# The seam between two layer stages of an eight-core kernel: a layer normalisation moves from the end of one stage into the next, a last sum goes to the general path, and a clearing of buffers waits

**Profiler page.** One profiled execution on the slowest core, in us unless ns is written; L12 is line 12 of the kernel. 1 busy time (PEld: TensorE's weight loads), 2 busy tenths in 40 slices (PEclk: granted clock), 3 DMA queues, 4 the chain that ended last, 5 costly groups with the idle time before them and its releaser, 6 DMA issues. The chain is left out here.

```text
span 481.2 us, 8494 instructions; the slowest of 8 cores (467.1 to 481.2 us)
## 1 busy us (share of the span) xinstructions
PE 410.6 (85%) x2819; PEld 261.3 (54%) x2819; DVE 332.6 (69%) x889; ACT 310.9 (65%) x725; POOL 180.8 (38%) x194
## 2 busy tenths in 40 slices
PE   4979678898998999888378859999999779999994
PEld 2558334343666666656134635366666426777772
DVE  3697385859577878788484445688882439889873
ACT  5398855666464728274633656499992649888882
POOL 3238423030230706070291012447300148887830
PEclk9696889999999999999878889989999988888886
DMA  8756481000000000000078603743000045000000
GB/s 207 210 157 203 146 240 23 2 0 2 0 1 1 1 1 0 1 2 0 2 174 248 241 1 82 180 92 89 3 2 0 23 125 116 3 1 2 1 2 23
DMA packets 15025, 31.39 MB, mean 65 GB/s; under 512 B 4884, under 2 KB 9316, under 8 KB 14180
## 3 DMA queue, kind: packets, MB, share of 16 engines
q1 hardware_dynamic: 14980, 30.82, 23.5%
HBM read 28.84 MB, written 1.97 MB: 64 GB/s over the span
## 5 line engine op out<-in xcount | busy, mean ns | idle before, releaser
L1682 ACT ACTIVATE l_sc<-l_sc,l_nmax 128x512 f32<-128x512 f32 (+3 forms) x128 | 81.1, 636 | 14.7 <-DVE l_nmax L1747 14.3
L1747 DVE CUSTOM_DVE_ANT_0 l_sc<-bank,l_gb 128x512 f32<-128x512 f32 (+3 forms) x128 | 72.2, 584 | 15.2 <-PE bank L1622 14.7
L1629 PE MATMUL bank<-ident,l_sc 128*128 128x128 f32 x416 | 74.8, 300 | 4.2 <-ACT l_sc L1682 3.2
L1629 PEld LDWEIGHTS bank<-ident,l_sc 128*128 128x128 f32 x416 | 55.6, 152 | 23.4 <-ACT l_sc L1682 14.6
L1715 POOL TENSOR_TENSOR l_gb<-l_position_bias,l_gate 128x512 f32<-128x512 f32 x56 | 58.5, 1062 | 14.7 <-DVE l_nmax L1747 14.7
L1622 PE MATMUL bank<-k_stack,q_stack 96*128 96x512 bf16 (+3 forms) x128 | 46.6, 374 | 0.8 <-DMA k_stack<-l_parts_dram_k 0.8
L869 POOL TENSOR_TENSOR l_lda_upto<-l_upto,l_lda 128x512 f32<-128x512 f32 x16 | 16.1, 1039 | 72.7 <-DVE l_lda L1015 72.7
L1609 DVE COPY l_PT<-bank 128x512 f32<-128x512 f32 (+3 forms) x64 | 37.6, 587 | 3.9 <-PE bank L1629 3.3
L689 PE MATMUL bank<-l_xe,l_position_bias 128*128 128x512 f32 x64 | 33.4, 652 | 3.6 <-PEq L43 3.6
L1639 PE MATMUL bank<-l_PT,l_vm 128*32 128x128 f32 x832 | 32.5, 297 | 0.9 <-DVE l_PT L1609 0.9
L1607 ACT ACTIVATE l_PT<-bank 128x512 f32<-128x512 f32 (+3 forms) x64 | 32.0, 500 | 0.0
(11 more groups left out here) (392 smaller groups left out, 918.0 us busy)
## 6 DMA issues: line engine op xcount, KB each, us to landing
l_position_bias<-l_bias_rows_dram SPq DMA_DIRECT2D x16, 448.0 KB, 5.6
l_position_bias<-in_w SPq DMA_DIRECT2D x2, 2048.0 KB
l_xe<-moe_pick SPq DMA_DIRECT2D x1, 2048.0 KB, 10.9
l_position_bias<-moe_coef SPq DMA_DIRECT2D x1, 2048.0 KB, 10.7
l_share<-l_share_dram SPq DMA_DIRECT2D x4, 512.0 KB, 6.8
q_stack<-l_parts_dram_q SPq DMA_DIRECT2D x2, 864.0 KB
k_stack<-l_parts_dram_k SPq DMA_DIRECT2D x6, 288.0 KB
l_parts_dram_q<-l_parts SPq DMA_DIRECT2D x6, 128.0 KB, 1.8
```

What stands on the lines that cost most here:

```text
L1629: last = pe.transpose(ps[TURN_BANKS[n % NTURN]][:, j * P:(j + 1) * P], sc[:, n % RING_TILES, j * P:(j + 1) * P], mem["ident"][:, :])
L1682: act.activation(sc[:, n % RING_TILES, 0:k], sc[:, n % RING_TILES, 0:k], ACT.Exp, scale=-1.0, bias=nmax[:, n:n + 1], accum_out=rsum[:, i, ...
L1747: dve.tensor_tensor_reduce(sc[:, n % RING_TILES, 0:k], mem["ps"][SCORE_BANKS[n % NBUF]][:, 0:k], b, 1.0, 3e38, ALU.add, ALU.min, nmax[:, n ...
```

**Starting point.**

| what | value |
|---|---|
| time, median of 3 runs (lowest to highest) | 482.82 us (481.04 to 484.04) |
| the profiled execution's own time, and its span on core 3 | 483.0 us, 481.2 us |
| spans of the eight cores | 467.1 to 481.2 us |
| busy share: TensorE, VectorE, ScalarE, GpSimd | 85%, 69%, 65%, 38% |
| granted TensorE clock, core 3, 231 to 234 us / 239 to 243 us / 245 to 247 us / 247 to 249 us | 1.00 / 0.50 / 0.62 / 1.00 |
| TensorE busy, core 3, 234 to 243 us | 0.00 us of 9.00 us |
| the normalisation, core 3: first Ln (L70) starts, last product (L78) starts | 233.43 us, 235.20 us |
| butterfly scaling (L197), 128x129 f32 on VectorE, 8 of them | 481 to 1903 ns each |
| butterfly multiply and add (L200), 128x129 f32 on VectorE, 8 of them | 335 to 342 ns each |
| clearing one piece of a stack (L1534), 32x2048 bf16 on GpSimd, 8 of them, from 239.58 us to 254.20 us | q_stack: 1797 to 1958 ns each |

**Computes.**

```python
xn = _layernorm(x, axis=-1)
s = _L0_attn_ref(xn, ...)            # recurrence: step t reads y of step t-1 through W_rxbc, W_rdt
g = _silu(_L0_ffn_ref(xn, ...))      # eight experts
x = x + s * g
xn = _layernorm(x, axis=-1)          # the normalisation that the change moves
s = _L1_attn_ref(xn, ...)            # causal softmax(Q K^T) V
g = _silu(_L1_ffn_ref(xn, ...))      # three cycles of:
#   tf = coupling_net(out); out = out + coupling(gf, tf) * twist(out),  gf from the mean of xn over the sequence
x = x + s * g
...
def _layernorm(x, axis=-1, eps=1e-05):
    m = jnp.mean(x, axis=axis, keepdims=True)
    v = jnp.var(x, axis=axis, keepdims=True)
    return (x - m) / jnp.sqrt(v + eps)
```

**Modification.**

- The layer-0 stage now does only the centring, the squares and the mean of squares of the normalisation; the reciprocal root (Ln and Exp on ScalarE) and the product (VectorE) are done at the head of layer 1's stage, half by half. TensorE's first layer of the coupling network waits for them, and so does the reduction to `gm`, which moves behind the small scalings of constants.
- The last increment is no longer copied to `Yb` by ScalarE and added to `Y` by GpSimd at the end of the recurrence; a stage of its own, `last_sum`, does both before each pass of the loop on the general path.
- In layer 1's stage GpSimd clears the stacks only after VectorE's butterfly steps (`up_read`).

```diff
+def norm_squares(act, s, mem, banks):
     for h, cols in enumerate(HALVES):
         act.wait_ge(s["n_centred"], h + 1)
-        act.activation(sq[:, cols], ps[banks[h]][:, 0:HALF], ACT.Square).then_inc(s["n_squared"], 1)
+        act.activation(mem["n_sq"][:, cols], mem["ps"][banks[h]][:, 0:HALF], ACT.Square).then_inc(s["n_squared"], 1)
...
+            with nc.Fori(0, TOK - SWEEPS):
+                last_sum(nc, m)
                 recurrence(nc, mem, [m], out)
...
+def last_sum(nc, m):
+    with stage(nc, "copied") as (block, s):
+        @block.scalar
+        def _(act):
+            for cols in HALVES:
+                act.activation(m["Yb"][:, :, 1 + cols.start:1 + cols.stop], m["t1"][:, :, cols], ACT.Copy).then_inc(s["copied"], 1)
+
+        @block.gpsimd
+        def _(pool):
+            for q, cols in enumerate(HALVES):
+                pool.wait_ge(s["copied"], q + 1)
+                pool.tensor_tensor(m["Y"][:, :, cols], m["Y"][:, :, cols], m["Yb"][:, :, 1 + cols.start:1 + cols.stop], ALU.add)
...
@@ recurrence, GpSimd
-            for j in range(2):
-                keep(LAST, j)
@@ recurrence, ScalarE
-                norm_on_scalar(act, s, mem, NORM_BANKS)
-                t1, Yb = sweeps[LAST]["t1"], sweeps[LAST]["Yb"]
-                for q, cols in enumerate(HALVES):
-                    act.wait_ge(s["diff"], q + 1)
-                    act.activation(Yb[:, :, 1 + cols.start:1 + cols.stop], t1[:, :, cols], ACT.Copy).then_inc(s["fed_back"], 1)
+                norm_squares(act, s, mem, NORM_BANKS)
@@ recurrence, VectorE
-                norm_on_vector(dve, s, mem, out["xn"], NORM_BANKS)
                 dve.wait_ge(s["worst_mm"], 1)
@@ attend_and_couple, GpSimd
+            pool.wait_ge(s["up_read"], 1)
             clear_stacks(pool, stacks, range(0, 8))
@@ attend_and_couple, TensorE, layer()
                     elif c:
                         pe.wait_ge(s["read"], (c - 1) * PIECES + k + 1)
+                    else:
+                        pe.wait_ge(s["in_out"], k + 1)
@@ attend_and_couple, ScalarE
+            for h, cols in enumerate(HALVES):
+                act.activation(mem["n_rs"][:, cols], ps[NORM_BANKS[2 + h]][:, 0:HALF], ACT.Ln, bias=mem["eps"][:, 0:1]).then_inc(s["in_ln"], 1)
+                act.wait_ge(s["in_ln"], h + 1)
+                act.activation(mem["n_rs"][:, cols], mem["n_rs"][:, cols], ACT.Exp, scale=-0.5).then_inc(s["in_rstd"], 1)
             act.preload_act_table_set("gelu_and_others")
@@ attend_and_couple, VectorE
-            dve.tensor_reduce(gm[:, :], xn[:, :], AX.X, ALU.add).then_inc(s["gm_done"], 1)
             all_loaded(dve)
             (three small tensor_scalar, unchanged)
+            for h, cols in enumerate(HALVES):
+                dve.wait_ge(s["in_rstd"], h + 1)
+                dve.tensor_tensor(xn[:, cols], ps[NORM_BANKS[h]][:, 0:HALF], mem["n_rs"][:, cols], ALU.mult).then_inc(s["in_out"], 1)
+            dve.wait_ge(s["in_out"], 2)
+            dve.tensor_reduce(gm[:, :], xn[:, :], AX.X, ALU.add).then_inc(s["gm_done"], 1)
```

More of the change, by code:

```diff
@@ L60, in norm_on_tensor, with norm_on_scalar @@
         pe.matmul(ps[banks[2 + h]][:, 0:HALF], mem["ones_mean"][:, :], mem["n_sq"][:, cols], start=True, stop=True).then_inc(s["n_var"], 1)
-def norm_on_scalar(act, s, mem, banks):
-    ps, sq, rs = mem["ps"], mem["n_sq"], mem["n_rs"]
+def norm_squares(act, s, mem, banks):
     for h, cols in enumerate(HALVES):
         act.wait_ge(s["n_centred"], h + 1)
-        act.activation(sq[:, cols], ps[banks[h]][:, 0:HALF], ACT.Square).then_inc(s["n_squared"], 1)
+        act.activation(mem["n_sq"][:, cols], mem["ps"][banks[h]][:, 0:HALF], ACT.Square).then_inc(s["n_squared"], 1)
+def norm_on_scalar(act, s, mem, banks):
+    ps, rs = mem["ps"], mem["n_rs"]
+    norm_squares(act, s, mem, banks)
     for h, cols in enumerate(HALVES):
@@ L146, in layer0 @@
                 setup_stage(nc, mem, A, x0, m, start, mix, f, prepare, bias_dram, prepared, w_in, w_dt, raw, conv_w, conv_b, vec, w_out, w_raw, wdt_raw)
-            out = dict(worst=worst, flag=flag, w_out=w_out, x0=x0, x1=x1, xn=xn, gate=gff, scaled=mix["sq"])
+            out = dict(worst=worst, flag=flag, w_out=w_out, x0=x0, x1=x1, gate=gff, scaled=mix["sq"])
             recurrence(nc, mem, [start] * START_SWEEPS + [m] * SWEEPS, out, mix, prepared["experts_loaded"], routed, later)
@@ L1213, in step @@
         return (c * LAYERS + l) * PIECES + k
-    with stage(nc, *NORM, "scaled_across", "across", "up_turned", "up_done", "up_read", "gm_done", "half_done", "arc_done", "base_done", "gc_mm", "gc_act", "mm", "acted", "twisted", "fixed_done", "tw_done", "read",
+    with stage(nc, *NORM, "in_ln", "in_rstd", "in_out", "scaled_across", "across", "up_turned", "up_done", "up_read", "gm_done", "half_done", "arc_done", "base_done", "gc_mm", "gc_act", "mm", "acted", "twisted", "fixed_done", "tw_done", "read",
                "q_mm", "k_mm", "v_mm", "q_done", "k_done", "v_done", "s_mm", "sc_done", "exp_done", "inv", "diag_done", "t_mm", "copied", "pv_done",
```

**Estimate beforehand.** Around the seam the stage end was taken to bound the kernel, not an engine's work. Stage end 3.2 us plus 0.3 us made 3.5 us, 482.8 to 479.3 us, range 476.9 to 481.9 us.

**After the run.** The kernel now needs 1.3% less time.

The changed kernel took 476.35 us (median of 4 runs, 475.12 to 477.46), the kernel before 482.98 us beside it (4 runs, 481.04 to 484.04): a ratio of 0.9871, 95% interval 0.9834 to 0.9908, so 6.6 us or 1.4% less by the medians. I had forecast 479.3 us, 0.7% less. The profiled execution took 477.09 us; its slowest core was core 1, with a span of 475.3 us (core 3 before, 481.2 us).

A forecast was written before the change was run, and what follows sets the result against it.

The forecast's parts named there:

- Stage end: End of layer 0's stage: moves forward from GpSimd's sum (237.89 us) to the flag (234.7 us), 3.2 us.
- Normalisation hidden behind TensorE's late start: Head of layer 1: the moved 2.2 us hide entirely if TensorE's late start stays tied to the stage's beginning.
- Clearing later: Head of layer 1: frees VectorE's butterfly scalings of up to 1903 ns; worth at most TensorE's 0.4 us wait.
- I had said 1.1: Head of layer 1: VectorE's butterfly begins some 1.1 us earlier instead of 3.2; shorter scalings make up for it.
- near 261 us: Layer 1's stage: GpSimd's later clearing ends near 261 us, long before layer 2 needs the stacks.
- The sum: Whole kernel: 3.2 + 0.3 = 3.5 us gained, 482.8 to 479.3 us, faster by 0.7%.

The follow-up runs named there:

- the repeats: Changed kernel and kernel before timed again, no edit, on three chips: ratios 0.988, 0.9948 and 0.9912.

**Why the prediction was wrong: right at the seam, wrong in taking the slowest core's rest as fixed.**

**The main cause.** The change shortens the way from layer 0's stage to layer 1's by 3.0 us on every core. From the transpose of the largest increments to TensorE's first matmul of layer 1 the kernel before took 9.9 us, mean of eight cores, in two traces alike; the changed kernel took 6.7 to 7.1 us in four traces. Nothing else differs by as much in all of them. The other 3 us or so of the measured 6.6 us lie for the most part in which cores drew a low clock outside the seam. A stretch at a granted clock of 0.81 in the last stage adds 7 to 8 us to a core, and a coupling step with its clock at 0.50 for part of the time up to 3.7 us. In the traced executions the slowest core of either kernel had that stretch, but only the one of the kernel before had a slow coupling step with it (23.3 instead of 21.1 us).

**Stage end: right.** I said that the stage end moves from GpSimd's sum to the flag, 3.2 us earlier. It moved from 3.96 us behind the transpose to 0.67 us, 3.3 us; layer 1's first ScalarE instruction moved from 5.89 to 2.80 us behind the transpose, 3.1 us. With the last sum and its copies alone put back the way to the first matmul was 0.9 us longer, with the normalisation's end alone put back 1.7 us longer: both parts were needed, since each had been an end of its own.

**Normalisation hidden behind TensorE's late start: right.** I said that TensorE's first matmul comes late for a reason tied to the stage's beginning, so that the moved normalisation hides in it. In the changed kernel the first matmul came 1.8 to 3.2 us behind the end of the first product, on every core of four traces. With the normalisation put back ahead of the flag, and so nothing to wait for, TensorE still started 3.6 to 4.7 us behind ScalarE's first instruction. What I left open there, the traces show: a 16 KB transfer of the kind "instruction" runs at the head of the stage, and on all 80 cores of ten traces the first matmul comes 1.4 to 1.7 us behind its end (1.2 us once), whether that end lies 4.3 or 9.2 us behind the transpose. The Trainium skill, "Runtime: NRT & Kernel Launch", section "Instruction fetch mechanics", says that a taken branch to code that is not loaded forces a fetch before the engine goes on. The traces agree with it as far as they go: the transfer stands right behind the branch on the flag. With the 448 KB bias loads issued later the first matmul came 0.7 us earlier in the mean (6.3 instead of 7.1 us behind the transpose on the same chip) and nearly alike on all cores (6.2 to 6.6 us), so a part of the late start comes from those transfers running beside the instruction transfer.

**Clearing later, "worth at most 0.4 us": right as a step from the kernel before, wrong as its worth.** In the kernel before GpSimd cleared buffers beside VectorE's butterfly steps on weights; the change lets it wait. The head of layer 1, from TensorE's first matmul to the first coupling product, took 11.3 us before and 11.2 us after. But with the clearing alone put back into the changed kernel it took 13.4 us, up to 17.3 us on one core. An earlier stage start brings TensorE to the butterfly's result earlier, while VectorE, with the normalisation ahead, begins only 1.3 us earlier (I had said 1.1); scalings of up to 1.9 us beside the clearing (0.28 us without it) would then have cost 2.2 us of the 3.0. The Trainium skill, "SBUF — State Buffer", section "Who interferes with whom", names `tensor_scalar` among the VectorE operations that can be shut out while GpSimd holds a port that both share. The trace agrees: operations of 0.15 us took 1.2 to 1.3 us beside the clearing, the multiply-adds 1.12 us for four with it and 1.14 without. The clearing itself ended at 257.0 us on core 1, not near 261 us as I had said, which cost nothing.

**The sum: the step that failed.** I took 3.5 us from the median of 482.8 us as if everything behind the seam stayed as it was on the slowest core. It did not: the time is that of the slowest of eight cores, and in the trace of before two handicaps met on it. Core 3 had a coupling step of 23.3 us (21.1 on the slowest core of the changed kernel) and a last stage of 108.7 us at a granted clock of 0.83 (100.6 us on the same core after, at 0.96). Four cores of before had such a last stage, 107.7 to 109.1 us; of the changed kernel two, with 107.8 and 109.1 us. The profiled spans differ by 5.9 us: 2.9 us are seam and head of layer 1, 2.2 us the coupling step, 0.7 us the way up to the seam, where the changed kernel has the same instructions up to the last copies, and 0.1 us what follows the coupling. The 3.5 us themselves were close: 3.0 us at the seam and 0.1 us in the head of layer 1.

**What shows that this rest is not owed to the seam.** On a second and a third chip, where no trace had the slow last stage and few executions show its sign, the kernel before took 475.95 and 477.77 us instead of 483, and the change gained 0.5% (ratio 0.9948, interval 0.9918 to 0.9979) and 0.9% (0.9912, 0.9879 to 0.9945). On the first chip of the repeats both kinds of executions occur: among those without a core at a mean clock of 0.919 or less (in six traces the sign of the slow last stage) the changed kernel took 472.4 us (3 executions) and the kernel before 475.8 us (4), among those with one 480.8 us (3) and 484.2 us (13). So there, too, the change is worth 3.4 us like against like. The mean over all cores' spans, in which one slow core counts an eighth, fell by 4.2, 3.5 and 3.5 us on the three chips. That is close to the 3.0 us of the traces; the 0.5 to 1.2 us between them I can't place. Two sets of runs of the same kernel before differed by 0.2% (interval up to 0.6%), so single comparisons of this kernel can't tell 3 from 4 us.

**What stays open.** On the chip of the repeat that gave 483.67 and 477.21 us, the kernels with one part put back took 481.4 to 482.0 us, 4.2 to 4.8 us more than the changed kernel, while the one step that each was made for grew by 0.9 to 2.2 us. Two things are mixed into this. The coupling step differs from trace to trace, so that from the transpose to the last coupling product the put-back kernels took 41.7 to 43.2 us, the changed kernel 39.4 to 40.9 us and the kernel before 42.7 to 42.9 us. And 17 of their 19 executions have a core at a clock of 0.919 or less, as 13 of 17 of the kernel before do, but only 3 of 6 of the changed kernel. Either the slow last stage fell on them more often by chance, or the changed kernel meets it less often. It does meet it: two of its four traces have it on two cores. More than that the runs don't settle. The Trainium skill, "TensorE: Matmul & The Clock Gate", section "Seeing it yourself", tells of a limiter that takes a whole die to 13/16 of the clock when three of its cores run dense matmuls. The level agrees with the traces' 0.81, but in the changed kernel's trace cores 0 and 1 had it in the last stage while cores 2 and 3 of the same die did not (core 3 stood at 0.96), so here it does not hold for a whole die.

**What to carry to other kernels.**

A barrier between two stages is passed when the last instruction ahead of it ends, so look for what stands last there without being needed by the next stage; here it was two things behind each other, a sum and a normalisation, and taking away only one gives only its own part. What is moved behind the barrier is free as long as some engine starts late anyway, and what competes with it there (a clearing on GpSimd beside VectorE's scalings) has to move too, or it takes the gain back. Where the time is the slowest of eight cores, size a gain of half a per cent by steps that all cores share and by the mean of their spans, and widen the range for the median by what the slowest core's clock can do.

**What the runs showed of the hardware.**

- In the last stage pairs of cores (0 and 1, 4 and 5, 6 and 7 in different executions; 0 to 3 in one) had a granted clock of 0.81 for 75 to 90 us in all and took 107.7 to 110.8 us instead of 98.6 to 101.7 us. No trace on the second and third chip has it for over 6 us.
- A wait of 1.78 us of TensorE, with 2.21 us of work in the 4 us around it, was followed by 16 us at a granted clock of 0.50 (1.2 GHz), in which the twist matmuls took 1.92 instead of 1.02 us.
- TensorE's first matmul behind the branch came 3.1 to 5.0 us behind ScalarE's first instruction, and 1.4 to 1.7 us behind the end of a 16 KB instruction transfer (1.2 us on one core of 80). Behind the transpose it came after 6.2 to 7.7 us on the cores of the changed kernel, and after 6.2 to 6.6 us when the bias loads were issued later.
- On VectorE `tensor_scalar` of 128x129 f32 took 0.28 us alone and up to 1.9 us beside GpSimd's clearing; the multiply-add of the same size took 0.33 to 0.35 us either way.
